# Attention over two transformer layers: probabilities times values as float32 products on two column halves, turned tiles copied by ACT alone

## The chip, the cores and the metric

The kernel runs on the 8 cores of one Trainium2 chip, one program on all of them. A core has TensorE (matmul, called PE in the profile; its weight loads are PEld), VectorE (DVE), ScalarE (ACT), GpSimd (POOL) and SyncE (SP), which here only issues transfers. Time is device microseconds of the slowest core. The kernel before takes 373.85 us (median of 3 runs, 372.62 to 375.26).

## What is computed

Two transformer layers on x of shape 4 x 512 x 128: in each a self-attention, a cross-attention on 32 context rows and a feed-forward, all with a residual and behind an adaptive layer norm. The change touches the self-attention. For layer 0 (layer 1 has no rotation):

```
h = _adaln(x, cond, ...)
q = _rope(_heads(h @ wq)); k = _rope(_heads(h @ wk)); v = _heads(h @ wv)     # 16 heads of 64
sim = jnp.einsum('bhnd,bhmd->bhnm', q, k) * DH ** (-0.5)
a = jax.nn.softmax(sim, axis=-1)
o = jnp.einsum('bhnm,bhmd->bhnd', a, v)
x = o.reshape(b, n, 1024) @ wo + bo + x
```

## The kernel before

Each core has one of the 4 batches and half of its rows as its own. Layer 0 is computed for all 512 rows, layer 1's queries only for the core's 256 (its keys and values for 512). The heads are taken in pairs: g = 0 to 7 are the pairs of layer 0, g = 8 to 15 those of layer 1.

The work of a pair is cut into steps, and every engine runs its own steps in the order of one table, STARTS, that gives a start number to each step; only the order counts. Semaphores, counted out from the same table, hold an engine back until what a step needs is there. An engine never passes a waiting step. The steps of a pair:

- `q`, `k`: projections, three products each of fp32r parts (high and low), into a PSUM bank (L781 to L783). In layer 0 DVE and POOL rotate them (L1401, L725), ACT and POOL or DVE split them into high and low.
- `sm` (L915): the scores of 128 query rows against 512 keys, both heads, on 64-row halves of the array, into one of two `s_pair` banks. Layer 0 has 4 such tiles a pair, layer 1 has 2.
- `max` (L1411, DVE) and `exp` (L1178, ACT, one for each tile and head), into `probs`.
- `recip` (DVE), `r` (PE), `rc` (ACT, L1199): the row sums' reciprocals, turned; SP writes them to memory and reads them back spread over the partitions as `r_sb` (L667, L676), which waits for the pair before to have used it.
- `t` (L925): the turned tile of 128 keys x all queries of one head, 8 a pair, 4 (layer 1: 2) transposes each.
- `tc` (L1192, ACT): the turned tile is rounded to fp32r, `pT_hi`; `tl` (L1424, DVE): the rest, `pT_lo`. pT has one buffer; `tc` of pair g and a head waits for `av` of pair g-1 and that head.
- `av` (L947, L948): one head's values times probabilities. Values lie as `v2`, 64 high columns beside 64 low ones, so a product fills 128 columns; 4 key tiles x (pT_hi, pT_lo) = 8 products. The upper 64 rows of the result hold the high part, the lower 64 the low one.
- `o` (L1436, DVE): times `r_sb`, into `oT`, one of 8 slots a half layer.
- `out` (L960): half a layer's output projection for 256 rows: 2 x 8 float32 products with `wo`, whose rows stand twice, once for each half of `oT`'s rows. `wo` and `oT` hold half a layer; `wol` reloads `wo` (L656).

`t`, `av`, `r`, `q`, `k`, `v`, `out` share 4 PSUM banks `pj_bank` in a ring: a step waits until the step four before it has been emptied. `v` makes a tile of values (16 of them); ACT rounds it (L1152), DVE keeps the rest (L1390). L837 (folding the cross-attention's values) and L789 (products that keep TensorE from resting) are not changed.

## Time and profile before

| | us |
|---|---|
| median of 3 runs | 373.85 (372.62 to 375.26) |
| profiled execution, span of the slowest core (3) | 371.8 |
| spans of the 8 cores | 364.8 to 371.8 |
| DVE busy | 270.7 (73%) |
| ACT busy | 189.4 (51%) |
| POOL busy | 78.9 (21%) |
| pT_lo (L1424) and pT_hi (L1192), 128 each | 65.4 on DVE and 55.7 on ACT |
| row maxima (L1411), 48 | 57.9 on DVE |
| L947 and L948, 128 each | 44.7 and 41.8 on PE |
| output projections (L960), 192 records | 22.4 on PE |

The profile names instructions by engine, line and tile. "Idle before" is the time in which the engine waited ahead of a group, and what released it. A float32 product appears as two records. The chain that ended last is 43% TensorE, 27% DVE, 9% issue, 7% ACT, 6% POOL and 6% transfers. Matmul records overlap their followers, so a busy TensorE is not one at its peak; distances between starts say more.

### The profile page before, as it was taken

The numbers are of one execution on the slowest core, as the hardware profiler recorded it, in microseconds if no ns is written. First come the engines' busy times: TensorE is split into PE (matmuls) and PEld (weight loads), VectorE is DVE, ScalarE is ACT, GpSimd is POOL, SyncE is SP. The second block draws the span as 40 slices with busy tenths as digits, with TensorE's granted clock in tenths as the row PEclk, the third lists the DMA queues.
The fourth block names the chain that finished last, engine by engine and source line by source line (L and its number), as shares of the span: only waits on it lengthen the run. The fifth ranks groups of instructions, "written<-read, shape, count | busy, mean of one in ns | idle before, by whom it ended". The sixth has DMA issues, their size and how long they took to land.

```text
span 371.8 us, 5980 instructions; the slowest of 8 cores (364.8 to 371.8 us)
## 1 busy us (share of the span) xinstructions
PE 311.3 (84%) x2000; PEld 251.8 (68%) x2000; DVE 270.7 (73%) x630; ACT 189.4 (51%) x468; POOL 78.9 (21%) x75
## 2 busy tenths in 40 slices
PE   0373897999999889999879698997789899988786
PEld 0242675666777776777879697895457678768776
DVE  2997738799999798886577806457688888863752
ACT  2313457786786578783014203425687788550113
POOL 1047976304382950000032000000000000000000
PEclk9996858699999999999999958579969999999999
DMA  7993102110110230112100510000001110210000
GB/s 174 218 224 99 30 20 93 29 47 15 57 58 2 85 115 21 39 56 60 56 2 0 156 44 3 0 2 28 1 28 31 28 31 30 85 41 19 3 0 14
DMA packets 11966, 19.00 MB, mean 51 GB/s; under 512 B 1696, under 2 KB 5920, under 8 KB 11936
## 3 DMA queue, kind: packets, MB, share of 16 engines
q1 hardware_dynamic: 11072, 17.05, 16.2%
q10 hardware_dynamic: 864, 1.57, 1.7%
q8 instruction: 16, 0.26, 0.3%
q14 instruction: 14, 0.11, 0.1%
HBM read 18.43 MB, written 0.18 MB: 50 GB/s over the span
## 4 chain that ended last, share of the span: by engine, by line
PE 43%; DVE 27%; issue 9%; ACT 7%; POOL 6%; DMA 6%; SPq 0%; DVEq 0%; ACTq 0%
PE pj_bank L925 6%; DVE negmax L1411 6%; PE s_pair L915 4%; PE pj_bank L947 4%; DVE pT_lo L1424 4%; DMA r_sb<-r_s 4%; PE pj_bank L948 3%; PE pj_bank L960 3%; PE pj_bank L789 3%; PE pj_bank L818 3%; PE s_pair L983 2%; PE s_pair L982 2%; POOL rot L725 2%; POOL rot L727 2%; ACT probs_a L1178 2%
## 5 line engine op out<-in xcount | busy, mean ns | idle before, releaser
L1424 DVE TENSOR_TENSOR pT_lo<-pj_bank,pT_hi 128x512 fp32r<-128x512 f32 (+1 forms) x128 | 65.4, 550 | 9.1 <-ACT pT_hi L1192 8.6
L1192 ACT CAST pT_hi<-pj_bank 128x512 fp32r<-128x512 f32 (+1 forms) x128 | 55.7, 489 | 21.5 <-PE pj_bank L925 21.0
L1411 DVE TENSOR_REDUCE negmax<-s_pair 128x2 f32<-128x1024 f32 x48 | 57.9, 1216 | 4.7 <-PE s_pair L915 4.7
L1178 ACT ACTIVATE probs_a<-s_pair,negmax 128x512 f32<-128x512 f32 x64 | 43.9, 694 | 14.6 <-DVE negmax L1411 14.3
L925 PE MATMUL pj_bank<-ident,probs_a 128*128 128x128 f32 x256 | 47.0, 288 | 5.0 <-DVE pT_lo L1424 3.0
L947 PE MATMUL pj_bank<-pT_hi,v 128*128 128x512 f32 (+1 forms) x128 | 44.7, 366 | 2.5 <-DVE v L1390 1.4
L925 PEld LDWEIGHTS pj_bank<-ident,probs_a 128*128 128x128 f32 x256 | 30.3, 144 | 18.4 <-issue 8.1
L948 PE MATMUL pj_bank<-pT_lo,v 128*128 128x512 f32 (+1 forms) x128 | 41.8, 343 | 0.0
L915 PE MATMUL s_pair<-k_hi,q_hi 64*128 64x512 f32 x96 | 25.8, 532 | 13.1 <-POOL k_lo L745 6.8
L947 PEld LDWEIGHTS pj_bank<-pT_hi,v 128*128 128x128 f32 x128 | 24.6, 192 | 10.1 <-DVE pT_lo L1424 4.5
L725 POOL TENSOR_TENSOR rot<-rot,rope_cs 128x512 f32<-128x512 f32 x16 | 21.8, 1365 | 43.2 <-DVE rot L1402 43.2
L1144 ACT CAST h_hi<-h_f 128x256 fp32r<-128x256 f32 x10 | 4.0, 405 | 46.1 <-DVE h_f L1378 46.1
L915 PEld LDWEIGHTS s_pair<-k_hi,q_hi 64*128 64x128 f32 x96 | 9.8, 198 | 24.6 <-issue 8.1
L948 PEld LDWEIGHTS pj_bank<-pT_lo,v 128*128 128x128 f32 x128 | 24.6, 192 | 2.4
L925 PE MATMUL pj_bank<-ident,probs_b 128*128 128x128 f32 x128 | 24.9, 277 | 0.0
L719 POOL TENSOR_TENSOR x_own<-x_own,bias_rows 128x256 f32<-128x256 f32 x2 | 1.5, 727 | 110.5 <-DVE h_f L1370 110.5
L1178 ACT ACTIVATE probs_b<-s_pair,negmax 128x512 f32<-128x512 f32 x32 | 22.0, 693 | 3.2 <-PE pj_bank L925 2.0
L1436 DVE TENSOR_TENSOR oT<-pj_bank,r_sb 128x512 f32<-128x512 f32 (+1 forms) x32 | 17.5, 552 | 8.3 <-DMA r_sb<-r_s 4.3
L789 PE MATMUL pj_bank<-ident 128*128 128x128 f32 x160 | 20.5, 278 | 3.2 <-DVE oT L1436 2.0
L960 PE MATMUL pj_bank<-wo,oT 128*128 128x128 f32 x192 | 22.4, 276 | 0.0
L727 POOL TENSOR_TENSOR rot<-rot 128x512 f32<-128x512 f32 x16 | 21.9, 1367 | 1.3
L960 PEld LDWEIGHTS pj_bank<-wo,oT 128*128 128x128 f32 x192 | 21.8, 192 | 0.3 <-issue 0.2
(188 smaller groups left out, 670.2 us busy)
## 6 DMA issues: line engine op xcount, KB each, us to landing
r_sb<-r_s SPq DMA_DIRECT2D x16, 256.0 KB, 3.5
stage<-w SPq DMA_DIRECT2D x11, 256.0 KB, 2.7
wo<-wo SPq DMA_DIRECT2D x4, 512.0 KB, 3.6
r_sb<-r_s SPq DMA_DIRECT2D x16, 128.0 KB, 3.0
raw<-w ACTq DMA_DIRECT2D x6, 256.0 KB, 7.6
raw<-w SPq DMA_DIRECT2D x3, 384.0 KB, 12.8
rot<-w SPq DMA_DIRECT2D x2, 384.0 KB, 6.4
rope_cs<-tables SPq DMA_DIRECT2D x1, 544.0 KB, 12.2
```

What stands on the lines that cost most here:

```text
L725: pool.tensor_tensor(swapped, swapped, sin, ALU.mult).then_inc(S["sin_mul"], 1)
L727: pool.tensor_tensor(out, out, swapped, ALU.add).then_inc(S["rope_add"], 1)
L789: pe.matmul(pj("warm", k)[:, 0:P], ident[:, :], ident[:, :], start=True, stop=True)
L915: ins = pe.matmul(out[:, head, :], q[half(head), c, ts], k[half(head), c, :], start=(n == 0), stop=(n == 2))
L925: ins = pe.transpose(pj("t", g, head, kt)[:, t * P:(t + 1) * P], prob_rows(g, t)[:, head, kt * P:(kt + 1) * P], ident[:, :])
L947: pe.matmul(pj("av", g, head)[:, 0:n], lhs, pT_hi[:, head, kt, 0:n], start=(kt == 0), stop=False)
L948: ins = pe.matmul(pj("av", g, head)[:, 0:n], lhs, pT_lo[:, head, kt, 0:n], start=False, stop=(kt == KT - 1))
L960: ins = pe.matmul(acc("out", li, hf, c)[:, t * P:(t + 1) * P], oT[:, h, ts], wo[:, h, :], start=(t == 0 and h == 0), stop=(h == HALF_HEADS ...
L1178: act.activation(prob_rows(g, t)[:, head, :], scores("sm", g, t)[:, head, :], ACT.Exp, bias=negmax[:, g % 2, t, head:head + 1], accum_out= ...
L1192: act.copy(pT_hi[:, head, kt, 0:n], pj("t", g, head, kt)[:, 0:n]).then_inc(S["pt_hi_made"], 1)
L1411: dve.tensor_reduce(negmax[:, g % 2, t, :], scores("sm", g, t)[:, :, :], AX_X, ALU.max, negate=True).then_inc(S["max_made"], 1)
L1424: dve.tensor_tensor(pT_lo[:, head, kt, 0:n], pj("t", g, head, kt)[:, 0:n], pT_hi[:, head, kt, 0:n].bitcast(F32), ALU.subtract).then_inc(S[ ...
```

## The change

Values are kept once, in float32 (`v_sb`), and so is the turned tile (`pT`). `av` is one step a pair: for each key tile the product of head 0 goes to rows 0 to 63 of the bank (columns 0 to 63 of the array) and that of head 1 to rows 64 to 127, both float32. `o` is one product a pair; `oT` and `wo` hold a pair in one slot, a whole layer in 8 slots, so `out` needs 2 x 4 products and `wo` is loaded once a layer. `tc` copies without rounding and waits for the whole `av` of the pair before. `tl` and `vl` are gone: TURNED_DVE, the list of turned tiles that DVE would copy, is empty.

```
-        v2 = sb("v2", [P, KT, H, 2 * DH], F32R)
-        oT = sb("oT", [P, HALF_HEADS, N])
+        v_sb = sb("v_sb", [P, KT, H, DH])
+        oT = sb("oT", [P, PAIRS, N])
-        wo = sb("wo", [P, HALF_HEADS, D])
+        wo = sb("wo", [P, PAIRS, D])
-        pT_hi = sb("pT_hi", [P, 2, KT, N], F32R)
-        pT_lo = sb("pT_lo", [P, 2, KT, N], F32R)
+        pT = sb("pT", [P, 2, KT, N])
...
-    "av": (172, 200, 224, 248, 274, 301, 352, 366, 430, 458, 482, 506, 530, 544, 564, 575, 876, 892, 923, 941, 972,
-        990, 1012, 1034, 1084, 1088, 1110, 1131, 1152, 1164, 1180, 1188),
+    "av": (190.5, 239.5, 301, 366, 448.5, 496.5, 544, 575, 885.5, 941, 986.5, 1034, 1088, 1124.5, 1158.5, 1188),
...
-            def weigh(g, head):
+            def weigh(g):
...
-                claim("av", g, head)
+                claim("av", g)
                 for kt in range(KT):
-                    pe.wait_ge(S["pt_lo_made"], at("pt_lo_made", "tl", g, head, kt))
-                    lhs = v2[:, kt, 2 * p + head, :]
-                    pe.matmul(pj("av", g, head)[:, 0:n], lhs, pT_hi[:, head, kt, 0:n], start=(kt == 0), stop=False)
-                    ins = pe.matmul(pj("av", g, head)[:, 0:n], lhs, pT_lo[:, head, kt, 0:n], start=False,
-                                    stop=(kt == KT - 1))
+                    for head in range(2):
+                        turned = (g, head, kt)
+                        if turned[1:] in TURNED_DVE:
+                            pe.wait_ge(S["pt_dve"], at("pt_dve", "tl", *turned))
+                        else:
+                            pe.wait_ge(S["pt_act"], at("pt_act", "tc", *turned))
+                        ins = pe.matmul(pj("av", g)[half(head), 0:n], v_sb[:, kt, 2 * p + head, :],
+                                        pT[:, head, kt, 0:n], start=(kt == 0), stop=(kt == KT - 1))
                 ins.then_inc(S["av_done"], 1)
...
-                    for h in range(HALF_HEADS):
-                        ts = slice((c * GT + t) * P, (c * GT + t + 1) * P)
-                        ins = pe.matmul(acc("out", li, hf, c)[:, t * P:(t + 1) * P], oT[:, h, ts], wo[:, h, :],
+                    for h in range(HALF_PAIRS):
+                        ts, p = slice((c * GT + t) * P, (c * GT + t + 1) * P), hf * HALF_PAIRS + h
+                        ins = pe.matmul(acc("out", li, hf, c)[:, t * P:(t + 1) * P], oT[:, p, ts], wo[:, p, :],
...
                 if g:
-                    act.wait_ge(S["av_done"], at("av_done", "av", g - 1, head))
+                    act.wait_ge(S["av_done"], at("av_done", "av", g - 1))
...
-                act.copy(pT_hi[:, head, kt, 0:n], pj("t", g, head, kt)[:, 0:n]).then_inc(S["pt_hi_made"], 1)
+                act.copy(pT[:, head, kt, 0:n], pj("t", g, head, kt)[:, 0:n]).then_inc(S["pt_act"], 1)
...
-                h = (2 * p + head) % HALF_HEADS
-                dve.tensor_tensor(oT[:, h, 0:n], pj("av", g, head)[:, 0:n], r_sb[:, head, 0:n], ALU.mult
-                                  ).then_inc(S["o_made"], 1)
+                dve.tensor_tensor(oT[:, p, 0:n], pj("av", g)[:, 0:n], r_sb[:, 0:n], ALU.mult).then_inc(S["o_made"], 1)
```

On TensorE, in a late pair of layer 0 before the change: after the first scores of the next pair (L915) comes the turn of the reciprocals (L933), another score tile, and then the weighing of head 1.

```order
L915 MATMUL s_pair<-k_hi,q_hi 128x512 x2
L915 MATMUL s_pair<-k_hi,q_lo 128x512 x2
L915 MATMUL s_pair<-k_lo,q_hi 128x512 x2
L933 MATMUL pj_bank<-ident,recips 8x128
L915 MATMUL s_pair<-k_hi,q_hi 128x512 x2
L915 MATMUL s_pair<-k_hi,q_lo 128x512 x2
L915 MATMUL s_pair<-k_lo,q_hi 128x512 x2
L947 MATMUL pj_bank<-pT_hi,v 128x512
L948 MATMUL pj_bank<-pT_lo,v 128x512
L947 MATMUL pj_bank<-pT_hi,v 128x512
```

The same place after the change (L907 is the scores' line, L943 the weighing, L925 the reciprocals).

```order
L907 MATMUL s_pair<-k_hi,q_hi 128x512 x2
L907 MATMUL s_pair<-k_hi,q_lo 128x512 x2
L907 MATMUL s_pair<-k_lo,q_hi 128x512 x2
L943 MATMUL pj_bank<-pT,v_sb 64x512 x8
L925 MATMUL pj_bank<-ident,recips 8x128
L907 MATMUL s_pair<-k_hi,q_hi 128x512 x2
L907 MATMUL s_pair<-k_hi,q_lo 128x512 x2
L907 MATMUL s_pair<-k_lo,q_hi 128x512 x2
```

The weighing of both heads now stands ahead of the reciprocals and of the second score tile; the weighing of head 0, which stood between the turns some 15 rows earlier, is in it.

On ACT, at the same moment, before: the first three turned tiles of the new pair, the reciprocals, four exponentials.

```order
L1192 CAST pT_hi<-pj_bank 128x512 x3
L1199 COPY r_row<-pj_bank 8x128
L1178 ACTIVATE probs_a,sums<-s_pair,negmax 128x512 x4
L1192 CAST pT_hi<-pj_bank 128x512 x2
L1178 ACTIVATE probs_b,sums<-s_pair,negmax 128x512
```

And after.

```order
L1184 COPY pT<-pj_bank 128x512 x3
L1191 COPY r_row<-pj_bank 8x128
L1170 ACTIVATE probs_a,sums<-s_pair,negmax 128x512 x4
L1184 COPY pT<-pj_bank 128x512 x2
L1170 ACTIVATE probs_b,sums<-s_pair,negmax 128x512
```

ACT's order is the same; what its first copy waits for is not.

## Rows read from the trace of the kernel before

**Rows 1.** The page: TensorE's totals, and DVE's low parts of turned tiles.

```profile
PE 311.3 (84%) x2000; PEld 251.8 (68%) x2000; DVE 270.7 (73%) x630; ACT 189.4 (51%) x468; POOL 78.9 (21%) x75
...
L1424 DVE TENSOR_TENSOR pT_lo<-pj_bank,pT_hi 128x512 fp32r<-128x512 f32 (+1 forms) x128 | 65.4, 550 | 9.1 <-ACT pT_hi L1192 8.6
```

**Rows 2.** Stages, cut at the first turned tile of pairs: length, busy us, clock.

```profile
core 3: us, PE busy (x) PEld busy (x) DVE busy (x) ACT busy (x) POOL busy (x), PEclk, DMA share, GB/s
60.98:75.48 14.50, 11.44 (x60) 8.49 (x62) 11.77 (x15) 9.77 (x24) 6.93 (x5) 0.76 0.19 54
75.48:87.64 12.16, 11.81 (x73) 8.31 (x69) 11.43 (x18) 10.01 (x27) 0.00 (x0) 1.00 0.13 45
87.64:128.84 41.20, 39.46 (x240) 29.31 (x241) 37.69 (x62) 27.39 (x71) 24.87 (x20) 1.00 0.15 46
128.84:141.28 12.44, 11.14 (x88) 9.72 (x88) 11.61 (x17) 9.71 (x24) 6.31 (x5) 1.00 0.26 86
153.40:165.52 12.12, 11.68 (x75) 8.40 (x72) 10.89 (x15) 9.87 (x27) 0.00 (x0) 1.00 0.13 45
270.90:280.00 9.10, 8.57 (x45) 6.02 (x45) 7.77 (x15) 7.86 (x23) 0.00 (x0) 0.65 0.10 29
280.00:318.70 38.70, 36.98 (x259) 28.99 (x258) 31.51 (x69) 28.84 (x86) 0.00 (x0) 1.00 0.14 38
...
323.63:329.41 5.78, 4.50 (x35) 3.67 (x32) 3.94 (x11) 4.54 (x16) 0.00 (x0) 1.00 0.15 46
```

**Rows 3.** Timeline of ACT in a late pair: start, length, what, [idle before].

```profile
153.40 1.57 ACT L1192 CAST pT_hi<-pj_bank 128x512 fp32r<-128x512 f32 x3
...
155.97 0.69 ACT L1178 ACTIVATE probs_a<-s_pair,negmax 128x512 f32<-128x512 f32 x1 [0.90 <-DVE negmax L1411]
...
162.27 0.69 ACT L1178 ACTIVATE probs_b<-s_pair,negmax 128x512 f32<-128x512 f32 x1 [0.23 <-DVE negmax L1411]
...
163.71 0.59 ACT L1192 CAST pT_hi<-pj_bank 128x512 fp32r<-128x512 f32 x1 [0.66 <-PE pj_bank L925]
...
165.52 1.08 ACT L1192 CAST pT_hi<-pj_bank 128x512 fp32r<-128x512 f32 x2
```

**Rows 4.** Timeline of TensorE: the first and last of one head's 8 weighing products.

```profile
149.00 0.47 PE L947 MATMUL pj_bank<-pT_hi,v 128*128 128x512 f32 x1
...
150.72 0.40 PE L948 MATMUL pj_bank<-pT_lo,v 128*128 128x512 f32 x1
```

**Rows 5.** Stages of line L837 alone: its first 0.46 us, and all of it.

```profile
251.38:251.84 0.46, 0.46 (x8) 0.46 (x10) 1.00 0.00 0
251.38:252.92 1.54, 1.54 (x32) 1.27 (x32) 1.00 0.29 77
```

**Rows 6.** Timeline of TensorE: two output projections, 32 float32 products.

```profile
175.61 7.41 PE L960 MATMUL pj_bank<-wo,oT 128*128 128x128 f32 x64
```

**Rows 7.** Timeline of TensorE: from scores (64 rows) to turns (128 rows).

```profile
158.04 0.39 PE L915 MATMUL s_pair<-k_lo,q_hi 64*128 64x512 f32 x2
158.36 0.44 PE L925 MATMUL pj_bank<-ident,probs_a 128*128 128x128 f32 x2
```

**Rows 8.** Timeline, end of layer 0: fetch of the reciprocals, last products with them.

```profile
167.35 0.26 ACT L1199 COPY r_row<-pj_bank 8x128 f32<-8x128 f32 x1 [0.26 <-PE pj_bank L933]
...
170.27 0.79 SPq L676 DMA_DIRECT2D r_sb<-r_s  x2
...
174.27 1.29 DVE L1436 TENSOR_TENSOR oT<-pj_bank,r_sb 128x512 f32<-128x512 f32 x2 [0.81 <-DMA r_sb<-r_s]
```

**Rows 9.** Timeline of DVE at the start of layer 1's attention.

```profile
257.05 1.28 DVE L1390 TENSOR_TENSOR v<-pj_bank,v 128x512 fp32r<-128x512 f32 x2
258.25 0.42 DVE L1384 TENSOR_TENSOR h_lo<-h_f,h_hi 128x256 fp32r<-128x256 f32 x1
```

**Rows 10.** Timeline, end of layer 1: the same two.

```profile
332.39 1.58 SPq L676 DMA_DIRECT2D r_sb<-r_s  x2
...
336.68 0.76 DVE L1436 TENSOR_TENSOR oT<-pj_bank,r_sb 128x256 f32<-128x256 f32 x2 [1.38 <-DMA r_sb<-r_s]
```

More of the change, by code:

```diff
@@ L37 @@
 STAGES = 2
+TURNED_DVE = ()
 WARM_PRODUCTS = 2
@@ L363, in instances @@
             ("bias", [ncs for ncs in norms if ncs != (1, 0, 1)]),
-            ("v vc vl", values), ("q k hi_q hi_k lo_q lo_k recip r rc rd", by_pair), ("rot_q rot_k sum_q sum_k", rotated),
+            ("v vc", values), ("q k hi_q hi_k lo_q lo_k recip r rc rd av o", by_pair), ("rot_q rot_k sum_q sum_k", rotated),
             ("sm max", [(g, t) for g in pairs for t in range(QTS[g // PAIRS])]),
             ("exp", [(g, t, h) for g in pairs for t in range(QTS[g // PAIRS]) for h in range(2)]),
-            ("t tc tl", turns), ("av o", heads), ("out", [(li, hf, c) for li in layers for hf in range(HALVES) for c in range(groups(li, 1))]),
-            ("half fout", tails), ("wol", [(0, 1), (1, 0), (1, 1)]), ("res", [(li, n, c) for li, c in tails for n in range(3)]),
+            ("t", turns), ("tc", [t for t in turns if t[1:] not in TURNED_DVE]),
+            ("tl", [t for t in turns if t[1:] in TURNED_DVE]), ("out", [(li, hf, c) for li in layers for hf in range(HALVES) for c in range(groups(li, 1))]),
+            ("half fout", tails), ("wol", [(1,)]), ("res", [(li, n, c) for li, c in tails for n in range(3)]),
             ("cq ra", chunks), ("rbc rbp", [cp for cp in chunks if cp[1] in SINE_POOL]),
@@ L673, in spread_recips @@
                 if g:
[L674 removed]
+                    sp.wait_ge(S["o_made"], at("o_made", "o", g - 1))
                 for head in range(2):
[L676 removed]
+                    sp.dma_start(r_sb[half(head), 0:n], r_s[g % 2, head:head + 1, 0:n].broadcast_to([DH, n])
                                  ).then_inc(r_in, 16)
```

81 lines of the change are left out of this document (34 added, 47 removed), and 12 rows, old and new, of the table STARTS.

## The prediction

> **What bounds the kernel now.** I read the page first. TensorE is busy 84% of 371.8 us, DVE 73%, ACT 51% [rows 1]: an average over stages, so the stages have to be read apart. The change touches two of them, the self-attention of layer 0 (about 61 to 183 us) and of layer 1 (about 257 to 341 us). I cut both with the table by stage at the moments when ACT starts the first turned tile of a head pair: one stretch is then one pair [rows 2]. A late pair of layer 0 takes 12.12 us; in it DVE is busy 10.89, ACT 9.87, TensorE 11.68. TensorE and DVE fill the pair, and ACT has 2.25 us of slack. ACT's timeline of that pair shows where the slack lies [rows 3]: 0.90 and 0.23 us waiting for a row maximum of DVE, 0.66 us for a turn of TensorE, the rest in small pieces. In none of them does it wait for the product of probabilities and values (the weighing, L947 and L948). In the middle stretches TensorE is busy 39.46 of 41.20 us and 36.98 of 38.70 us.
>
> **The change, part by part.** I name the weighing's length A, from its start to the signal that ACT sees.
>
> *The weighing itself.* Before, a head needs 8 products of 512 columns: the first starts at 149.00 us, the last at 150.72, and each is 0.235 us after the one before; with the tail of the last about 2.1 us a head [rows 4]. After, a pair needs 8 float32 products, alternately on the left and the right 64 columns. The trace has no float32 product of 512 columns. It has two relatives. One is the output projection, float32 on the whole array: 32 products of 128 columns (64 records, two for each) in 7.41 us, 0.23 us each [rows 6]. If nothing overlaps and the cost grows with the columns, 8 products of 512 columns take 8 x 4 x 0.23 = 7.4 us. The other is the folding of values (L837), float32, whose products alternate between two column positions just as the new ones do: in the first 0.46 us 8 records, so 4 products, 0.115 us each; all 16 take 1.54 us, but there the two row halves also overlap [rows 5]. From it A = 8 x 4 x 0.115 = 3.7 us. I take 3.7, since these rows share type and column alternation with the new ones. Bounds: 7.4 from above and 1.9 from below, the 8 products at the pace of today's [rows 4]. So TensorE's own work in a pair hardly changes (2 x 1.88 before). In layer 1, with 256 columns, A is half: 1.85 us.
>
> *The wait of ACT.* This is the part that costs. pT has one buffer. Before, the first copy of the next pair waits only for the weighing of head 0, long done; head 1 is weighed while ACT takes exponentials. Now it waits for both heads, and the table of starts puts the one weighing half a step ahead of that copy in pairs 0, 1, 4, 5 and 6. ACT is strictly in order: behind that copy stand the pair's row of reciprocals and four exponentials, and behind those TensorE's scores of the next pair. So ACT stands still through all of A. The loop of a late pair: ACT's work 9.87 [rows 2]; 0.3 us in which a copy waits for its turn (163.71 in [rows 3] is such a place, and the waits for DVE go, as DVE has 5.3 us less to do); 0.6 us until TensorE, after the last scores that ACT lets it start, begins to weigh; then 3.7. Together 14.5, where it was 12.12: +2.4. The other pairs in the same way: pair 1, 10.0 + 0.3 + 0.6 + 3.7 = 14.6, +2.4. Pair 4, 9.7 + 4.6 = 14.3, +1.9. Pair 6 has no scores of a next pair between (0.9 us less): 13.5, +1.4. Pair 0: ACT busy 9.77 of 14.50; of its 4.7 us of waiting I keep 3.7, as the weight splits on DVE stay ahead of the maxima: 9.8 + 3.7 + 0.6 + 3.7 = 17.8, +3.3. Sum of these five: +11.4.
>
> *The middle of layer 0* (87.64 to 128.84). Two output projections of half a layer lie here, now 8 products each instead of 16: 2 x 1.85 = -3.7. The stretch held five half weighings and now holds two whole ones: -2.0. Against it, the scores of pair 3 now stand behind an exponential that comes after five copies, which I put at +2.4. Net -3.3.
>
> *The end of layer 0.* From the first copy of pair 7 (165.52) to the product with the reciprocals (174.27) it is 8.75 us, set by the row of reciprocals going out and back (its second leg is issued at 170.27) [rows 8]. After: three copies 1.6 us, then the same 6.9 us from the row of reciprocals (167.35) to its use; the other branch, eight copies at 0.53 (three take 1.57, [rows 3]) and the waits between (4.9) and the weighing 3.7, gives 8.8. So nothing changes until there; then one product of 0.65 us instead of two (-0.6) and 3.7 us less of output projection, as it is 7.41 us today [rows 6, 8]: -4.2.
>
> *Layer 1.* Start: two low parts of v (1.28 us on DVE) stand ahead of h's low part at 257.05 [rows 9]; they go: -1.2. Pair 8: ACT 7.86 + 0.3 + 0.6 + 1.85 = 10.7 against 9.10, +1.6. The middle 38.70 us are TensorE's: half an output projection less (-1.85), half a weighing less (-0.95), a wait of ACT at pair 10 (+0.8), less waiting for DVE (-0.7): -2.7. Pair 13 gains a half weighing and a wait: +1.2. Pair 14: ACT 4.54 + 0.6 + 1.85 = 7.0 against 5.78, +1.2. End: today the reciprocals are fetched at 332.39, after the second head of pair 14, and used at 336.68, 7.3 us after 329.41 [rows 10]. After, the fetch starts about 0.7 us after the first copy and is back at 5.0, the copies (half as wide, an estimate from 0.53: 8 at about 0.36) and the weighing (1.85) are also done at 5.0. So -2.3, one small product less (-0.3), and half the projection (-1.8): -4.4. Sum of layer 1: -4.3.
>
> *Changes of array shape.* Scores (64 rows) and turns (128) alternate today: the last score pair starts at 158.04, the first turn at 158.36, 0.32 us later where score pairs follow each other at 0.23: 0.1 us a change [rows 7]. The new weighing has a shape of its own, so each of 16 adds one or two changes: +1.6. The Trainium skill (TensorEngine Tiling (Array Packing), Key Properties) says that a change of tiling mode drains TensorE. A drain would show in these rows as the 0.16 us by which a record outlasts its pace, and 32 of those would be 5.1 us instead of 1.6; the measured 0.1 is less, and I go by it.
>
> *Costed at nothing:* the turned tile's copy writes float32 instead of fp32r, same size; cover is not needed, as length and place stay. DVE loses 128 subtractions, 65.4 us of work [rows 1], and 16 of v: worth only what is counted above, since ACT's hole replaces the wait. wo is loaded in whole, under the first loads; if late, the projection of pair 3 would wait, 60 us later. The reciprocals are spread to 64 partitions a head instead of 128: under other work but at the two ends.
>
> **Sum.** +11.4 - 3.3 - 4.2 - 4.3 + 1.6 = +1.2 us on a span of 371.8: 373.0. The median of the runs shown is 373.85, 2.05 more than this span; so 375.0.
>
> **Rivals.**
> Forecast (0.64): about 375, own range 368 to 382. What I put at ACT's waits is the soft part.
> The halves overlap better than L837 shows, A near 1.9 (0.12): then each of the six places where A stands open in layer 0 gives back 1.8 and four in layer 1 give 0.9: 375 - 14.5 = 360.5. For it: a float32 record of 128 columns could be held back by its weight load. Against: L837's loads are short and its pace is still 0.115.
> The halves don't overlap (0.12): A = 7.4. Six open places at +3.7, two in the TensorE-bound middle at +3.7, eight in layer 1 at +1.85: 375 + 44 = 419. It decides once A is over about 4.5. Against: L837 [rows 5].
> The granted clock falls (0.12). In the stretch from 60.98 TensorE is busy 79% and its clock is 0.76 in the mean; in the late pairs it is 1.00 at 96% [rows 2]. After, a late pair has about 11.3 us of TensorE work in 14.5, 78%. If the half level (1.2 GHz) then covers three of the weighings, +11 us: 386. Against: pair 14 is busy 4.50 of 5.78, also 78%, at 1.00.
>
> **Numbers.** About 1% is what a measurement of this kernel can tell from no change. Faster by over 1% (under 370.1): the better overlap 0.12 and the low end of the forecast 0.12. Slower (over 377.6): 0.12, 0.12 and 0.16 of the forecast. The range 363 to 390 takes in the clock and most of the forecast; it leaves out no overlap (0.12) and half of the better overlap.
>
> **What would show it.** ACT idle 3 to 4 us ahead of the first pT of pairs 1, 2, 5, 6 and 7, released by TensorE's weighing line; late pairs of 14.5 us; weighing records in pairs, some 3.5 us from first to last; DVE under 55% busy in them; output projections of 1.85 us. It is wrong if late pairs stay near 12 us, or if the records of the weighing are 0.43 us apart one by one.

## The result, and the profile after

The changed kernel takes **382.55 us** in the median (380.8 to 394.43, 4 runs), the kernel before 373.94 us beside it. The ratio is 1.0195, with a 95% interval of 1.0127 to 1.0262: 2% slower, where 375.0 us was forecast as the likeliest and 363 to 390 us as the range. In many of the experiments below, and in one execution here, two or more cores hold a steady granted clock of 0.81 through most of layer 0 and lift the time of the kernel, so the experiments are read by the cores that don't: the median span of all cores with a mean clock of at least 0.88, called the *core span* below. It is 369.0 us before (368.4 to 369.7 on the four chips used) and 374.9 us for the changed kernel.

The page of the changed kernel (core 7 here), to be held against [rows 1]: busy time of the engines, and the groups that took the place of the low parts.

```profile
PE 304.4 (80%) x1904; PEld 224.8 (59%) x1904; DVE 195.6 (51%) x470; ACT 188.4 (49%) x468; POOL 78.8 (21%) x75
...
L1184 ACT COPY pT<-pj_bank 128x512 f32<-128x512 f32 (+1 forms) x128 | 56.2, 493 | 42.2 <-PE pj_bank L943 30.9
...
L943 PE MATMUL pj_bank<-pT,v_sb 128*64 128x512 f32 (+1 forms) x256 | 46.2, 505 | 0.9 <-ACT v_sb L1144 0.8
```

DVE has lost 75 us of work, TensorE 7, and the kernel is slower. The reason stands in the second row: ACT was idle for 42.2 us ahead of copies of turned tiles, and 30.9 us of that ended with the weighing, L943. Before, the same copies (L1192) had 21.5 us of idle time ahead of them, 21.0 of it for TensorE's turns (L925) and none that counted for the weighing:

```profile
L1192 ACT CAST pT_hi<-pj_bank 128x512 fp32r<-128x512 f32 (+1 forms) x128 | 55.7, 489 | 21.5 <-PE pj_bank L925 21.0
```

The table by stage, cut at the first copy of each head pair as in [rows 2], on core 3, the core shown before. The rows are pairs 0, 1, 2 and 3 together, 4, 5, 6, then 7 with all that lies between the layers, 8, 9 to 12, 13, 14, and the rest.

```profile
core 3: us, PE busy (x) PEld busy (x) DVE busy (x) ACT busy (x) POOL busy (x), PEclk, DMA share, GB/s
60.24:79.58 19.34, 14.69 (x74) 8.88 (x72) 7.02 (x7) 9.77 (x23) 6.39 (x5) 0.74 0.15 42
79.58:95.41 15.83, 13.53 (x72) 7.95 (x72) 8.15 (x12) 9.91 (x25) 4.54 (x4) 0.89 0.05 18
95.41:134.98 39.57, 35.11 (x207) 22.35 (x207) 22.24 (x33) 27.62 (x68) 18.88 (x16) 0.96 0.10 28
134.98:150.70 15.72, 13.38 (x84) 9.02 (x82) 6.66 (x9) 9.77 (x22) 7.78 (x6) 0.89 0.12 34
150.70:165.19 14.49, 11.50 (x73) 6.52 (x73) 5.70 (x6) 9.81 (x26) 0.00 (x0) 1.00 0.05 19
165.19:180.33 15.14, 12.15 (x67) 7.06 (x67) 4.53 (x6) 9.91 (x26) 0.00 (x0) 0.89 0.06 19
180.33:281.21 100.88, 85.21 (x561) 75.19 (x561) 57.02 (x186) 34.22 (x73) 9.24 (x13) 0.85 0.10 30
281.21:291.83 10.62, 9.72 (x54) 6.33 (x55) 5.30 (x8) 7.89 (x24) 0.00 (x0) 0.68 0.04 13
291.83:329.02 37.19, 33.64 (x233) 22.93 (x234) 16.71 (x27) 28.26 (x85) 0.00 (x0) 1.00 0.06 15
329.02:335.25 6.23, 6.13 (x48) 3.91 (x46) 2.56 (x4) 3.23 (x10) 0.00 (x0) 1.00 0.06 21
335.25:343.39 8.14, 6.00 (x33) 3.50 (x33) 0.60 (x3) 4.38 (x16) 0.00 (x0) 0.79 0.06 18
343.39:380.56 37.17, 30.28 (x242) 27.09 (x241) 17.49 (x59) 8.50 (x19) 1.45 (x2) 1.00 0.03 8
```

Pair 5, whose clock stays full, takes 14.49 us; the forecast was 14.5. Pairs 0, 1, 4 and 6 miss their forecasts by 1 to 2 us, and all four show a clock below 1.00. The same stages on core 1, pairs 0, 1, 4, 5 and 6:

```profile
62.76:79.86 17.10, 12.54 (x74) 7.69 (x72) 7.43 (x8) 9.77 (x24) 6.79 (x5) 0.90 0.17 47
79.86:94.13 14.27, 12.00 (x72) 6.89 (x72) 8.15 (x12) 9.80 (x26) 4.54 (x4) 1.00 0.06 20
133.67:148.95 15.28, 12.05 (x84) 7.86 (x82) 6.62 (x9) 9.66 (x22) 7.75 (x6) 1.00 0.13 35
148.95:163.44 14.49, 11.51 (x73) 6.52 (x73) 5.70 (x6) 9.80 (x25) 0.00 (x0) 1.00 0.05 19
163.44:177.04 13.60, 10.61 (x67) 6.04 (x67) 4.52 (x6) 9.80 (x25) 0.00 (x0) 1.00 0.07 21
```

Where the clock is full, pairs 1, 5 and 6 take 14.27, 14.49 and 13.60 us against forecasts of 14.6, 14.5 and 13.5. So the mechanism is there and has its size, and on top of it comes the clock. In the kernel before, pairs 1 to 6 are at 1.00 on all eight cores. Core 1 spans 372.6 us, core 3 380.6.

ACT's timeline on core 3 at the start of pair 5, and TensorE's around it:

```profile
150.70 1.56 ACT L1184 COPY pT<-pj_bank 128x512 f32<-128x512 f32 x3 [4.51 <-PE pj_bank L943]
```

```profile
146.62 0.39 PE L907 MATMUL s_pair<-k_lo,q_hi 64*128 64x512 f32 x2
146.94 3.65 PE L943 MATMUL pj_bank<-pT,v_sb 128*64 128x512 f32 x16
151.43 0.27 PE L925 MATMUL pj_bank<-ident,recips 128*8 128x128 f32 x1 [0.83 <-ACT pT L1184]
...
153.78 0.50 PE L907 MATMUL s_pair<-k_hi,q_hi 64*128 64x512 f32 x2 [1.18 <-ACT probs_a L1170]
...
159.08 0.44 PE L917 MATMUL pj_bank<-ident,probs_a 128*128 128x128 f32 x2 [0.97 <-ACT probs_b L1170]
```

A weighing is 3.65 us long (forecast 3.7), starts 0.32 us after the last scores (0.1 us for the change of shape, as costed), and ACT stands still over all of it. Behind it TensorE itself waits three times, 0.83, 1.18 and 0.97 us.

### The profile page after: what moved, and what is told of

It reads as the page before. It is cut to its first block, busy times and chain, and to the rows that moved or that the text cites. A ratio compares the mean times of both kernels' runs of the same rounds, so it can differ in the third digit from the quotient of the medians.

```text
span 380.7 us, 5594 instructions; the slowest of 8 cores (372.6 to 380.7 us)
## 1 busy us (share of the span) xinstructions
PE 304.4 (80%) x1904; PEld 224.8 (59%) x1904; DVE 195.6 (51%) x470; ACT 188.4 (49%) x468; POOL 78.8 (21%) x75
## 4 chain that ended last, share of the span: by engine, by line
PE 54%; DVE 13%; ACT 12%; issue 9%; SPq 4%; DMA 4%; POOL 3%; DVEq 0%; ACTq 0%
PE pj_bank L943 12%; PE pj_bank L917 10%; PE s_pair L907 8%; ACT probs_a L1170 4%; DMA stage<-w 4%; ACT pT L1184 3%; PE pj_bank L781 3%; PE pj_bank L773 3%; PE s_pair L978 2%; PE s_pair L977 2%; PE pj_bank L774 2%; PE pj_bank L775 2%; PE pj_bank L1007 2%; PE pj_bank L996 2%; DVE negmax L1396 2%
## 5 line engine op out<-in xcount | busy, mean ns | idle before, releaser
L1184 ACT COPY pT<-pj_bank 128x512 f32<-128x512 f32 (+1 forms) x128 | 56.2, 493 | 42.2 <-PE pj_bank L943 30.9
L917 PE MATMUL pj_bank<-ident,probs_a 128*128 128x128 f32 x256 | 49.7, 303 | 8.3 <-ACT probs_b L1170 4.3
L943 PE MATMUL pj_bank<-pT,v_sb 128*64 128x512 f32 (+1 forms) x256 | 46.2, 505 | 0.9 <-ACT v_sb L1144 0.8
L907 PE MATMUL s_pair<-k_hi,q_hi 64*128 64x512 f32 x96 | 27.1, 558 | 24.0 <-ACT probs_a L1170 14.0
L907 PEld LDWEIGHTS s_pair<-k_hi,q_hi 64*128 64x128 f32 x96 | 10.2, 205 | 36.4 <-ACT probs_a L1170 16.0
L943 PEld LDWEIGHTS pj_bank<-pT,v_sb 128*64 128x64 f32 x256 | 18.0, 142 | 23.1 <-issue 18.1
L1422 DVE TENSOR_TENSOR oT<-pj_bank,r_sb 128x512 f32<-128x512 f32 (+1 forms) x16 | 8.9, 554 | 30.1 <-PE pj_bank L943 30.1
L907 PE MATMUL s_pair<-k_hi,q_lo 64*128 64x512 f32 x96 | 22.2, 454 | 0.0
L781 PEld LDWEIGHTS pj_bank<-ident 128*128 128x128 f32 x160 | 20.3, 202 | 3.0 <-DVE cq_cos L1450 1.4
L907 PE MATMUL s_pair<-k_lo,q_hi 64*128 64x512 f32 x96 | 21.9, 447 | 0.0
L711 POOL TENSOR_TENSOR x_sb<-x_sb,bias_rows 128x256 f32<-128x256 f32 x4 | 2.9, 726 | 84.4 <-DVE h_f L1362 84.4
L917 PEld LDWEIGHTS pj_bank<-ident,probs_b 128*128 128x128 f32 x128 | 18.5, 158 | 0.0
```

The lines of the kernel that those rows point to most:

```text
L781: pe.matmul(pj("warm", k)[:, 0:P], ident[:, :], ident[:, :], start=True, stop=True)
L907: ins = pe.matmul(out[:, head, :], q[half(head), c, ts], k[half(head), c, :], start=(n == 0), stop=(n == 2))
L917: ins = pe.transpose(pj("t", g, head, kt)[:, t * P:(t + 1) * P], prob_rows(g, t)[:, head, kt * P:(kt + 1) * P], ident[:, :])
L943: ins = pe.matmul(pj("av", g)[half(head), 0:n], v_sb[:, kt, 2 * p + head, :], pT[:, head, kt, 0:n], start=(kt == 0), stop=(kt == KT - 1))
L1184: act.copy(pT[:, head, kt, 0:n], pj("t", g, head, kt)[:, 0:n]).then_inc(S["pt_act"], 1)
L1422: dve.tensor_tensor(oT[:, p, 0:n], pj("av", g)[:, 0:n], r_sb[:, 0:n], ALU.mult).then_inc(S["o_made"], 1)
```

## Experiments

All edits are to the changed kernel unless said otherwise. Differences in us are made from ratios to the kernel before, run on the same chip, times 374, where both sides have a ratio; otherwise from core spans. A core span leaves out the cores at 0.81, and of x7 only 12 of 32 cores are left, of x10 21 of 48: it says what a version takes where this clock does not come, not what the kernel takes.

| run | median us | ratio to before | core span us |
|---|---|---|---|
| changed kernel | 382.55 | 1.0195 (1.0127 to 1.0262) | 374.9 |
| x1 head by head | 400.18 | 1.0639 (1.0600 to 1.0677) | 392.3 |
| x2 weighing earlier | 379.85 | 1.0085 (1.0039 to 1.0131) | 371.4 |
| x3 two buffers | 381.38 | none | 362.0 |
| x4 projection doubled | 387.83 | 1.0316 (1.0272 to 1.0359) | 379.5 |
| x5 unused products | 386.78 | none | 371.4 |
| x6 copies on DVE | 390.97 | none | 372.5 |
| x7 two buffers, later | 378.09 | none | 356.3 |
| x8 x7 with copies on DVE | 376.17 | 0.9886 (0.9804 to 0.9969) | 355.3 |
| x9 before, heads joined | 413.40 | 1.0943 (1.0839 to 1.1046) | 406.8 |
| x10 release by tile | 382.26 | none | 360.9 |
| x11 x10, reciprocals first | 380.38 | none | 367.8 |
| x12 two buffers in layer 1 | 384.41 | none | 369.2 |

**x1. Do the halves run side by side because they alternate?**

```diff
-                for kt in range(KT):
-                    for head in range(2):
+                for head in range(2):
+                    for kt in range(KT):
```

> The changed kernel with one edit: the weighing issues the four products of head 0 first and then the four of head 1, instead of alternating between the left and the right 64 columns. Theory (the 3.65 us of a weighing in layer 0 come from two products that run side by side because neighbours in the order use different column halves): a weighing of layer 0 takes about 7 us, one of layer 1 about 3.5; +3.4 us in each of the 8 pairs of layer 0 and +1.7 in each of layer 1: about 41 us more than the changed kernel's 382.5, 424 us. Rival (a float32 product of 64 columns costs 0.43 us whatever its neighbour): no change, 382 us.

Measured: 1.0639, so 16.6 us more than the changed kernel. Both theories miss: alternation does matter, but head by head doesn't double the weighing. TensorE's timeline on core 7, and the stages of L943 alone over this one weighing, in thirds:

```profile
151.33 5.42 PE L943 MATMUL pj_bank<-pT,v_sb 128*64 128x512 f32 x16
```

```profile
151.30:153.05 1.75, 1.72 (x4) 0.60 (x5) 1.00 0.00 0
153.05:154.80 1.75, 1.75 (x9) 0.72 (x8) 1.00 0.00 0
154.80:156.80 2.00, 1.95 (x6) 0.41 (x3) 1.00 0.00 0
```

It is 5.42 us, between 3.65 and 7. A float32 product is two records. In the first third records run singly, one each 0.43 us, and by the order of issue they are head 0's; in the middle about twice as many are under way, so head 1's run beside head 0's; in the last they run singly again, head 1's alone. So products of the two halves run side by side even where they aren't neighbours in the order, but only up to a few records ahead. Eight products without any overlap would be, by this pace, 16 x 0.43 = 6.9 us (an estimate), close to the upper bound of 7.4 that the prediction took from the projection; the value that it took, 3.7, is the price of full overlap.

**x2. Is it enough to weigh earlier?** `av` of pairs 0, 1, 4, 5, 6, 8, 13 and 14 moved up in the table of starts:

```diff
-    "av": (190.5, 239.5, 301, 366, 448.5, 496.5, 544, 575, 885.5, 941, 986.5, 1034, 1088, 1124.5, 1158.5, 1188),
+    "av": (185.5, 234.5, 301, 366, 443.5, 491.5, 539.5, 575, 882.5, 941, 986.5, 1034, 1088, 1121.5, 1155.5, 1188),
```

> The changed kernel with only the weighings of pairs 0, 1, 4, 5, 6, 8, 13 and 14 moved two steps up in TensorE's order: ahead of the last turn of the next pair and its first scores, so that they run while ACT takes the pair's last two exponentials. Theory (ACT stands still through the whole weighing, and nothing else is late): ACT's idle time ahead of the next pair's first copy falls from 4.3 to about 2.5 us, 5 x 1.8 in layer 0 and 3 x 0.5 in layer 1 less: about 372 us. Rival (the first scores of the next pair now come 3.6 us later, their maximum is late, and ACT waits for DVE instead): 382 us, the same.

Measured: 1.0085, 4.1 us less than the changed kernel. Less than half of the 10 us forecast. ACT on core 1, at the start of pair 6:

```profile
159.69 1.56 ACT L1184 COPY pT<-pj_bank 128x512 f32<-128x512 f32 x3 [3.00 <-PE pj_bank L943]
...
162.45 0.69 ACT L1170 ACTIVATE probs_a<-s_pair,negmax 128x512 f32<-128x512 f32 x1 [0.89 <-DVE negmax L1396]
```

The hole shrinks from 4.3 to 3.00 us and 0.89 us come back as a wait for DVE's maximum, since the scores now stand behind the weighing. Both theories hold in part.

**x3. Two buffers.**

```diff
-        pT = sb("pT", [P, 2, KT, N])
+        pT = sb("pT", [P, 2, 2, KT, N])
...
-                if g:
-                    act.wait_ge(S["av_done"], at("av_done", "av", g - 1))
+                if g >= 2:
+                    act.wait_ge(S["av_done"], at("av_done", "av", g - 2))
```

> The changed kernel with two buffers of turned tiles, so that a copy waits for the weighing of the pair before the last; the order of steps is untouched. Theory (the wait for the weighing goes from the copies, but the row of reciprocals behind them is turned by TensorE after the weighing): the first one to three copies of a pair move into the hole, 0.53 us each in layer 0, ten or so of them, 0.37 in layer 1, and the rest of the hole stays in front of the row of reciprocals: 6 to 9 us less, about 374 us. Rival A (the single buffer is the whole cause): 3.7 us less in five pairs of layer 0 and 1.8 in three of layer 1, about 358 us. Rival B (TensorE's in-order weighing is the cause, whatever ACT may do): 382 us.

Measured: the core span falls by 12.9 us to 362.0; the one execution without cores at 0.81 took 367.74 us, less than any of the kernel before in this study (372.62). ACT on core 1 at the start of pair 6, and there the stages of pairs 5, 13 and 14:

```profile
152.04 1.60 ACT L1183 COPY pT<-pj_bank 128x512 f32<-128x512 f32 x3
156.66 0.26 ACT L1190 COPY r_row<-pj_bank 8x128 f32<-8x128 f32 x1 [3.02 <-PE pj_bank L924]
```

```profile
138.75:152.04 13.29, 11.49 (x75) 6.51 (x76) 5.63 (x6) 9.70 (x27) 0.00 (x0) 1.00 0.06 20
...
306.09:309.97 3.88, 3.88 (x31) 2.73 (x30) 1.91 (x3) 3.12 (x10) 0.00 (x0) 1.00 0.10 34
309.97:314.32 4.35, 4.25 (x35) 2.72 (x33) 1.20 (x3) 4.35 (x17) 0.00 (x0) 1.00 0.03 8
```

As the theory says, the three copies slide into the hole and 3.02 us of it remain in front of the row of reciprocals, whose turn (L924) stands behind the weighing in TensorE's order. A late pair falls from 14.49 to 13.29. The gain is larger than the 6 to 9 us expected. Pairs 13 and 14 go from 6.23 and 8.14 us to 3.88 and 4.35, and TensorE's clock stays full there. Part of that is only the cut, which follows the first copy: the stretch behind pair 14 grows from 37.17 to 38.96 us. From pair 8 to the end, core 1 takes 94.0 us instead of 99.3, 5.3 less.

**x4. What did the shorter projection give?**

```diff
-                    for h in range(HALF_PAIRS):
+                    for h in [h for h in range(HALF_PAIRS) for _ in range(2)]:
```

> The changed kernel with every product of the self-attention's output projection issued twice (which doubles what it adds), 16 a call as before the change; all else as in the changed kernel. Theory (a call's 8 saved products are 1.85 us each on TensorE's path at all six calls): +11 us, about 393 us. Rival (the two calls in the middle of layer 0 and the one in the middle of layer 1 lie under ACT's waits, so only the three at the ends of the layers count): +5.5 us, 388 us.

Measured: 1.0316, 4.5 us more. That is near the rival's 5.5, but not by its parts. In the middle of the layers ACT's waits cover half of a call or more: pairs 3, 4 and 12 grow by 0.9, 1.0 and 0.5 us, where a call is 1.85. The call at the end of the kernel costs all of it, the stretch behind pair 14 being 38.96 us instead of 37.17. These make 4.2 us. The two calls at the end of layer 0 take 7.41 us on core 3 instead of 3.84, but TensorE's wait for the layer norm behind them shrinks from 2.69 us to 0.90, and the stretch from pair 7 to pair 8 is no longer than before, 99.77 us against 100.88.

**x5. Is the rest the clock?** Products of ident with ident, in a bank that is overwritten behind them, where TensorE waits:

```diff
+                fill = 4 if (g, head, kt) in FILL else 2 if g == 14 and head == 1 else 0
+                if fill:
+                    claim("t", g, head, kt)
+                for _ in range(fill):
+                    pe.matmul(pj("t", g, head, kt)[:, 0:P], ident[:, :], ident[:, :], start=True, stop=True)
```

> The changed kernel with products added that nobody uses, in places where TensorE waits anyway: four ident x ident products of 128 columns (0.92 us) ahead of the wait for the exponentials at the first turn of pairs 1, 5, 6 and 7, and two (0.46 us) ahead of each of the four turns of head 1 of pair 14, in the bank that the turn then overwrites. Theory (the clock falls to the half level because TensorE stands still for some 0.5 to 1.7 us after a weighing, and that costs 1.4 us each time): the weighing of pair 14 is again at the full clock on all cores, the pair takes 6.7 us instead of 8.1, and fewer cores show 0.89 in the late pairs of layer 0: 2 to 4 us less, about 379.5 us. Rival (the clock is independent of these waits): pair 14 stays at 8.1 us or grows by the added products, 383 us.

Pair 14 is the clean case. TensorE on core 3 in the changed kernel, and then in x5:

```profile
335.68 1.21 PE L917 MATMUL pj_bank<-ident,probs_a 128*128 128x128 f32 x8 [0.53 <-ACT pT L1184]
338.60 0.27 PE L925 MATMUL pj_bank<-ident,recips 128*4 128x128 f32 x1 [1.71 <-ACT pT L1184]
...
339.95 3.33 PE L943 MATMUL pj_bank<-pT,v_sb 128*64 128x256 f32 x16
```

```profile
334.83 0.27 PE L932 MATMUL pj_bank<-ident,recips 128*4 128x128 f32 x1 [0.39 <-ACT pT L1191]
...
336.31 1.95 PE L950 MATMUL pj_bank<-pT,v_sb 128*64 128x256 f32 x16
```

In the changed kernel TensorE stands still for 0.53 and 1.71 us, the clock falls to its half level (1.2 GHz), and the same sixteen records take 3.33 us instead of 1.95. With the added products the second wait is 0.39 us (the first, 0.53, stays), the clock stays full on all eight cores, and the pair takes 6.87 us instead of 8.14, though TensorE does more. The forecast was 6.7. In layer 0 the four added products changed nothing that can be told: pairs 4, 5 and 6 still show 0.89 on some cores, with 16.0 us for pair 5 where it does and 14.5 where it doesn't. Which of TensorE's three waits there lets the clock fall stays open. The core span falls by 3.5 us.

The waits alone don't decide it. In x1 pair 14 has the same two, 0.52 and 1.71 us, on core 7:

```profile
356.33 0.27 PE L925 MATMUL pj_bank<-ident,recips 128*4 128x128 f32 x1 [1.71 <-ACT pT L1184]
```

There the clock stays full on all eight cores, and the pair takes 7.41 us. The weighings around the waits are longer in x1, 2.86 us instead of 1.95. So the clock stays up in x5 with more work in place of the wait, and in x1 with the wait as it was and more work beside it; what decides is not shown.

**x6. Is ACT's work the bound?** `TURNED_DVE` set to three of the eight tiles, with starts of their own on DVE.

```diff
-TURNED_DVE = ()
+TURNED_DVE = ((0, 3), (1, 1), (1, 3),)
```

> The changed kernel with three of a pair's eight copies of turned tiles given to DVE (the fourth of head 0, the second and fourth of head 1); one buffer of turned tiles, the weighing where the change has it. Theory (a late pair is ACT's work plus the weighing, and DVE has slack): ACT's work falls by 3 x 0.59 = 1.8 us where the copies stood on its path, so a late pair takes 12.8 instead of 14.5; about 1.8 in five pairs of layer 0 and 0.7 in three of layer 1: 371 us. Rival (the copies after the exponentials lie in waits for TensorE's turns, so handing them over frees nothing): 382 us.

Measured: core span 372.5, 2.4 us less; the late pairs are what they were. Pair 5 on core 1:

```profile
145.40:159.84 14.44, 11.51 (x73) 6.53 (x73) 7.49 (x9) 8.35 (x22) 0.00 (x0) 1.00 0.05 18
```

ACT has 1.5 us less work and the pair is 14.44 us against 14.49: for the late pairs the rival holds. (Pair 2 gains 2.5 us on this core, 15.79 against 18.26, of which the clock, 1.00 against 0.91, is a part, and pair 4 loses 2.0, 17.31 against 15.28, at 0.90 against 1.00.) A late pair is not ACT's work plus the weighing, as the prediction built it. It is a chain over TensorE, DVE and ACT (scores, maximum, exponential, turn), closed by the weighing, and ACT's own 9.9 us have waits in them into which copies fit.

**x7. Two buffers, and nothing behind the weighing that ACT needs.** On top of x3, in the table of starts (`recip` moves with `r`):

```diff
-    "av": (190.5, 239.5, 301, 366, 448.5, 496.5, 544, 575, 885.5, 941, 986.5, 1034, 1088, 1124.5, 1158.5, 1188),
+    "av": (197.5, 245.5, 301, 366, 454.5, 502.5, 544, 575, 885.5, 941, 986.5, 1034, 1088, 1124.5, 1158.5, 1188),
-    "r": (115, 195, 244, 307, 375, 453, 501, 551, 836, 870, 907, 948, 1022, 1051, 1083, 1149),
+    "r": (115, 190.2, 239.2, 307, 375, 448.2, 496.2, 543.5, 836, 870, 907, 948, 1022, 1051, 1083, 1149),
```

> Two buffers of turned tiles as in the run before, and in pairs 0, 1, 4 and 5 the weighing moved behind the second scores of the pair after next, with the reciprocals of the next pair turned ahead of it (that also in pair 6). Theory (what was left of the hole, 3.0 us ahead of the row of reciprocals in a late pair, is the in-order weighing ahead of that turn): ACT now works through the weighing, and a late pair is bound by TensorE's 11.5 us, 12 us instead of 13.3; in four pairs 1 to 1.5 us each: about 363 us. Rival (the third scores now come 3.7 us later and ACT waits for their maximum instead): 368 us, as with two buffers alone.

Pair 5 on core 2, and on core 0 of the same execution:

```profile
138.41:150.74 12.33, 11.36 (x75) 6.51 (x77) 5.70 (x6) 9.65 (x27) 0.00 (x0) 1.00 0.06 22
```

```profile
145.03:159.21 14.18, 13.35 (x75) 7.56 (x73) 5.79 (x6) 9.74 (x27) 0.00 (x0) 0.81 0.06 19
```

The theory holds where the clock is full: 12.33 us, core span 356.3, 18.6 us below the changed kernel. But in each of its four executions two or more cores were at 0.81, and the kernel's time is set by them: 378.09 us.

**x8. The same with copies on DVE.** On top of x7:

```diff
-TURNED_DVE = ()
+TURNED_DVE = ((0, 3), (1, 1), (1, 3),)
```

> The run before plus three of eight copies on DVE (ACT's work in a late pair 9.9 - 1.8 = 8.1 us). Theory (TensorE's 11.5 us are the bound once the hole is gone, but waits for ACT at the pair's turns shrink a little): 1 to 3 us less than the run before, about 361 us. Rival (DVE's copies now stand ahead of its maxima and the exponentials come late): 1 to 3 us more than the run before.

Measured: ratio 0.9886 (0.9804 to 0.9969), core span 355.3, 1.0 us below x7. This is the one version with an interval below the kernel before, by about 1%; the interval rests on two of the four executions, and in both of them four cores were at 0.81.

**x9. The wait alone, in the kernel before.** Both heads weighed one behind the other at the changed kernel's place in pairs 0, 1, 4, 5 and 6, high and low parts as before; in all pairs a copy waits for both.

```diff
-                    act.wait_ge(S["av_done"], at("av_done", "av", g - 1, head))
+                    act.wait_ge(S["av_done"], at("av_done", "av", g - 1, 1))
```

> The kernel before (high and low parts, 8 fp32r products a head, output projection unchanged), with one thing of the change alone: in pairs 0, 1, 4, 5 and 6 both heads are weighed one behind the other where the changed kernel weighs its pair, and a copy of head 0 waits for both, as one of head 1 did. The third turn of the next pair comes behind them, since a bank is needed. Theory (the loss comes from where the weighing stands and from the wait, whatever the products are): the pairs of layer 0 grow as in the changed kernel, the late ones from 12.1 to about 14.5 us or more, DVE's low parts adding a wait of their own; five pairs, 11 to 14 us more than before, with half-level stretches of the clock on top: about 388 us. Rival (the loss comes from the float32 products on half the array): the late pairs stay near 12.1 us and the time at 374 to 376 us.

Measured: 1.0943, 35 us more than before, far above the forecast of 14. ACT on core 2 at the start of pair 5:

```profile
156.19 1.07 ACT L1178 CAST pT_hi<-pj_bank 128x512 fp32r<-128x512 f32 x2 [4.46 <-PE pj_bank L934]
```

The hole of the changed kernel is there, 4.46 us, without float32 halves: the direction is settled. The size in layer 0 doesn't carry over. The third turn, which I had to move behind the weighing, waits 1.46 us, and the row of reciprocals another 1.16, until DVE's low parts free a bank, and the clock falls as well (19.55 us for this pair, at 0.83). In layer 1 nothing was moved and the wait alone is added; pairs 13 and 14 on core 2:

```profile
345.79:353.11 7.32, 6.50 (x48) 4.82 (x46) 5.64 (x12) 3.29 (x11) 0.00 (x0) 1.00 0.21 69
353.11:360.82 7.71, 5.12 (x33) 3.73 (x33) 3.87 (x11) 4.65 (x15) 0.00 (x0) 1.00 0.17 34
```

Pairs 13 and 14 were 4.93 and 5.78 us: +2.4 and +1.9. The changed kernel has 6.23 and, at full clock in x5, 6.87: +1.3 and +1.1. From pair 8 to the end, where the cut moves nothing in or out, the wait alone makes 107.1 us on core 2 out of 100.9 before on core 3, +6.2, and the changed kernel takes 99.4. So the rest of the change gives back more than the wait takes in layer 1; in layer 0 it doesn't.

**x10. One buffer, released tile by tile.** The weighing signals after each key tile (`av_done` counts four to a pair):

```diff
-                    act.wait_ge(S["av_done"], at("av_done", "av", g - 1))
+                    act.wait_ge(S["av_done"], at("av_done", "av", g - 1) - (KT - 1 - kt))
```

> The changed kernel with one edit: the weighing signals after each key tile, and a copy waits for the two products that read its own tile, not for all eight. One buffer, same order. Theory (as with two buffers: the first copies go into the hole, the row of reciprocals behind them still waits for its turn behind the weighing): pair 5 goes from 14.5 to 13.3 us, pair 4 to about 14, pairs 13 and 14 of layer 1 by 1 us or more each: 6 to 9 us less than the changed kernel, about 374 us. Rival (only the room of a second buffer helps, as the third copy of head 0 stands behind most of the weighing anyway): less than 2 us, 381 us.

Measured: core span 360.9, 14.0 us below the changed kernel and as good as a second buffer. But two or more cores were at 0.81 in all six executions, and the kernel takes 382.26 us, as the changed kernel does. ACT on core 0 at the start of pair 6, and pair 5's stage:

```profile
155.77 0.58 ACT L1186 COPY pT<-pj_bank 128x512 f32<-128x512 f32 x1 [1.76 <-PE pj_bank L945]
156.62 0.58 ACT L1186 COPY pT<-pj_bank 128x512 f32<-128x512 f32 x1 [0.27 <-PE pj_bank L945]
157.48 0.58 ACT L1186 COPY pT<-pj_bank 128x512 f32<-128x512 f32 x1 [0.27 <-PE pj_bank L945]
158.48 0.26 ACT L1193 COPY r_row<-pj_bank 8x128 f32<-8x128 f32 x1 [0.41 <-PE pj_bank L927]
```

```profile
142.46:155.77 13.31, 11.54 (x75) 6.52 (x73) 5.64 (x7) 10.02 (x26) 0.00 (x0) 1.00 0.06 21
```

The hole of 4.3 us is cut into 1.76, 0.27, 0.27 and 0.41; the pair takes 13.31 us, forecast 13.3.

**x11. x10 with the reciprocals turned ahead of the weighing.** With `recip`, the third turns and their copies moved to suit:

```diff
-    "r": (115, 195, 244, 307, 375, 453, 501, 551, 836, 870, 907, 948, 1022, 1051, 1083, 1149),
+    "r": (115, 190.2, 244, 307, 375, 448.2, 496.2, 543.5, 836, 870, 907, 948, 1022, 1051, 1083, 1149),
```

> The run before, and in pairs 1, 5, 6 and 7 the reciprocals are turned ahead of the weighing, the third turn of head 0 behind it, and ACT takes the row and the first two exponentials ahead of the third copy. Theory (what is left of the hole is the in-order turn of the reciprocals): ACT works through the weighing, pair 5 comes to 12.3 to 12.8 us, and so does pair 4; 3 to 5 us less than the run before, about 370 us. Rival (the wait moves to the second pair of exponentials, whose scores still stand behind the weighing): the same as the run before, 374 us.

Measured: core span 367.8, 6.9 us worse than x10. Pair 5 takes 13.69 us on core 2: ACT gets past the row of reciprocals and then waits 1.59 us for the maximum of the second scores, which stand behind the weighing. The rival holds, and more: against x10, pair 5 loses 0.4 us and pair 6 1.2 (13.60 against 12.40); where the rest of the 6.9 comes from was not traced. What helped in x7 needed the scores ahead of the weighing, and that needs the second buffer.

**x12. Two buffers in layer 1 only.** x3, with this wait:

```diff
-                if g >= 2:
-                    act.wait_ge(S["av_done"], at("av_done", "av", g - 2))
+                if g:
+                    act.wait_ge(S["av_done"], at("av_done", "av", g - 1 - layer(g)))
```

> The two buffers of turned tiles as before, but used for their purpose in layer 1 alone: in layer 0 a copy still waits for the weighing of the pair before. Theory (the hole of ACT in each layer is a cost of its own, and the steady granted clock of 0.81 that cores of the variants without holes show from pair 2 to the end of layer 0 comes with TensorE being kept busy in layer 0): layer 0 as in the changed kernel (pairs 5 and 6 at 14.5 and 13.6 us at full clock), layer 1 as with two buffers (pairs 13 and 14 at 3.9 and 4.3 us instead of 6.2 and 8.1; all of it 5.3 us less), the steady 0.81 on no more cores than in the changed kernel: about 377 us. Rival (the steady 0.81 comes with the chip or the moment, not with layer 0's density): it shows here in as many executions as in the variants without holes, and the time is 385 us or more.

Measured: core span 369.2, 5.7 us below the changed kernel (forecast 5.3). On core 5 pair 5 takes 14.49 us, pairs 13 and 14 3.90 and 4.34, and from pair 8 to the end 93.9 us: the holes of the two layers are costs of their own. The theory's other half falls: two or more cores were at 0.81 in six of seven executions, though layer 0 is the changed kernel's. The kernel before had such cores in one of seven on the same chip.

## Why the prediction missed its time, and what of it held

- **The length of the weighing** was right. 3.7 us taken, 3.65 measured; 1.85 in layer 1, 1.95 measured at full clock. It rested on L837 [rows 5], same type, same alternation, four times narrower. The shared condition was the alternation, as x1 shows (5.42 us without it).
- **ACT's hole** was right too. It is shown by the 30.9 us of the page, mostly taken away in x3 and x10 (core spans 12.9 and 14.0 us lower), and brought into the kernel before by x9. At full clock the pairs 1, 5 and 6 are within 0.3 us of the forecast. The working behind these numbers was partly lucky: it added ACT's work to the weighing, and x6 shows that ACT's work can fall by 1.5 us with no effect.
- **Pair 4** was put at 14.3 us and takes 15.28 at full clock. TensorE waits 1.71 us for DVE's sum after the projection there (core 1, 138.44 us), a link that the sum left out.
- **The middle of layer 0**: -3.3 forecast, 41.20 to 39.57 us measured, -1.6. Most of the difference is the clock: on core 0 pair 2 is at full clock and takes 16.88 us, where it takes 18.28 on core 3 at 0.91, and on core 0 pairs 2 and 3 together take 38.15, -3.1. That it comes so near is in part luck: of the two projections that the prediction counted here, the second starts at 128.37 us in the kernel before, 0.47 us ahead of the end of the stretch, and belongs to pair 4, and x4 shows that half of a shorter call is covered by waits.
- **The middle of layer 1**: -2.7 forecast, 38.70 to 37.19, -1.5, all at full clock. Here x4 shows why: doubling the call in pair 12 costs 0.5 us, so the 1.85 taken for it was 1.35 too much.
- **The end of layer 0** gained more than the 4.2 us forecast as far as the end of the projections. From the first copy of pair 7 to the product with the reciprocals, 8.75 us before [rows 8], it is 7.44 now; the projections then take 3.84 us instead of 7.41. Behind them TensorE waits 2.69 us for the layer norm instead of 0.91, and the whole stretch from pair 7 to pair 8 went from 105.38 us to 100.88, -4.5, where -5.4 was forecast (4.2 here and 1.2 at the start of layer 1). The last stretch of the kernel went from 42.39 us to 37.17, -5.2, forecast -4.4. On core 3:

```profile
187.77 0.69 DVE L1422 TENSOR_TENSOR oT<-pj_bank,r_sb 128x512 f32<-128x512 f32 x1 [6.80 <-PE pj_bank L943]
...
188.51 3.84 PE L955 MATMUL pj_bank<-wo,oT 128*128 128x128 f32 x32 [0.15 <-DVE oT L1422]
```

- **The step that failed is the clock.** "The granted clock falls" was a rival with a chance of 0.12 and 11 us, and its working laid the half level over the weighings, if a pair's 78% of TensorE work were too little. What happened is between the forecast and that rival: the weighings of layer 0 run at full clock (3.65 us, but for that of pair 0 on three cores, 4.3), and on each core some pairs have a half-level stretch in the scores and turns after a wait, worth about 1.5 us a pair (pair 1: 15.83 on core 3 against 14.27 on core 1; pair 6: 15.14 against 13.60), plus 1.3 us in pair 14 on all cores (x5). Core 3 against cores with a fuller clock, and against x5, makes 2.2 us in pair 0, 1.6 in pair 1, 1.4 in pair 2, 0.4 in pair 4, 1.5 in pair 6 and 1.3 in pair 14, 8.4 in all. Of pair 0's 2.2 some 1.6 were in the forecast's own starting row: it has 14.50 us at a clock of 0.76 [rows 2], where cores 0, 1 and 7 of the kernel before take 12.8 to 12.9 at full clock. The other 6.8 are most of the 7.6 by which the span of 380.6 lies above the 373.0 forecast; the misses of the other steps nearly cancel. It should have been a term of the sum with a size, not a case beside it: none of the eight cores of the kernel before shows a half-level stretch in pairs 1 to 6, every core of the changed kernel shows one to four, and a kernel's time is that of its slowest core. The prediction's argument against it was that pair 14 had 78% busy at full clock before. Its TensorE waits there were 0.63 and 0.65 us; after the change one is 1.71 us in one piece, and the clock falls. But x1 has the same 1.71 us at full clock, so what makes it fall, and what the prediction should have looked at in its place, stays open.

TensorE on core 7 in pair 1, the first and the second scores of pair 2 behind the weighing; the same two products take 0.50 us before the wait of 1.19 and 0.80 behind it:

```profile
81.82 0.50 PE L907 MATMUL s_pair<-k_hi,q_hi 64*128 64x512 f32 x2
...
83.97 0.80 PE L907 MATMUL s_pair<-k_hi,q_hi 64*128 64x512 f32 x2 [1.19 <-ACT probs_a L1170]
```

- **The chances**: 0.40 stood on slower by over 1%, which it is, 0.36 on about the same and 0.24 on faster. The likeliest time, +0.3%, lay in the middle one.

The Trainium skill (TensorEngine Tiling (Array Packing), Key Properties) says that tiles of the array work independently of each other; the trace agrees, with 3.65 us for what would be 6.9 us one by one.

## What to carry to other kernels

When steps are merged, ask who waited for the first half of what is now whole: here ACT's copies waited for one head's weighing and now wait for both, and that cost more than could be won by taking 128 instructions off DVE. A buffer should be released in the pieces in which it is refilled: signalling by tile (x10) took a few lines and lowered the core span as much as a second buffer. Neither lowered the kernel's median, which cores at 0.81 then set. And a wait put on TensorE can cost more than its length where the clock then falls: after a change, read the clock stage by stage on every core, and not only on the slowest.
